# State-space recurrence: one product with C over two PSUM banks in place of two products over one bank each

**Profile.** The page is one execution under the profiler, slowest core; times in us unless marked ns, Lnnn a source line. Parts: engine busy times, 40 slices in busy tenths (PEclk is TensorE's granted clock), DMA queues, the critical chain, the costliest instruction groups (busy, mean ns, idle before and its releaser), DMA issues. The chain is left out here.

```text
span 5737.1 us, 79616 instructions
## 1 busy us (share of the span) xinstructions
PE 5081.1 (89%) x26068; PEld 3035.9 (53%) x26068; DVE 4318.9 (75%) x8753; ACT 2963.0 (52%) x6267; POOL 2975.0 (52%) x1603
## 2 busy tenths in 40 slices
PE   7778777777875699999999999999999999998876
PEld 2223232223221477777655666666665556666765
DVE  3999999999999688888333577777763338994279
ACT  4776776777776477777111355555541114442232
POOL 4999899989989555555111344444431110003733
PEclk9899999989997799999999999999999999999987
DMA  5665556655655222223112111111111134445755
GB/s 134 145 153 144 136 141 153 149 135 146 150 138 120 69 89 84 87 89 95 45 55 73 35 34 34 34 34 34 45 40 55 55 113 141 149 149 137 185 157 178
DMA packets 501470, 593.79 MB, mean 103 GB/s; under 512 B 59702, under 2 KB 380996, under 8 KB 496964
## 3 DMA queue, kind: packets, MB, share of 16 engines
q1 hardware_dynamic: 486756, 579.36, 36.9%
q10 hardware_dynamic: 2016, 7.34, 0.4%
q0 software_dynamic: 12288, 2.00, 0.3%
HBM read 425.05 MB, written 180.37 MB: 106 GB/s over the span
## 5 line engine op out<-in xcount | busy, mean ns | idle before, releaser
L654 POOL TENSOR_TENSOR db<-durep,brep 128x2048 f32<-128x2048 f32 x256 | 1160.5, 4533 | 188.1 <-DVE p_h L561 177.3
L513 ACT ACTIVATE p_h<-dlrep,am 128x512 f32<-128x512 f32 x1024 | 704.5, 691 | 195.8 <-DVE hh L572 170.7
L561 DVE TENSOR_TENSOR_SCAN p_h<-p_h,hlast,db 128x512 f32<-128x512 f32 x576 | 719.9, 1282 | 0.0
L1259 POOL TENSOR_TENSOR rn<-n,mhalf 128x16 f32<-128x16 f32 x128 | 374.9, 2929 | 642.8 <-DVE n L1196 642.7
L349 PE MATMUL p_acc<-hh,fold 128*32 128x512 f32 x2048 | 314.6, 690 | 341.9 <-DVE hh L572 340.7
L572 DVE TENSOR_TENSOR hh<-p_h,crep 128x512 f32<-128x512 f32 x768 | 519.6, 677 | 0.0
L1263 POOL TENSOR_TENSOR rot_cos<-rot_cos,rot_sin 128x1024 f32<-128x1024 f32 x128 | 301.9, 2358 | 220.9 <-DVE rot_sin L1186 220.9
L1635 POOL TENSOR_TENSOR grstd<-grstd,mhalf 128x4 f32<-128x4 f32 x32 | 32.6, 1018 | 737.6 <-DVE grstd L1552 737.5
L975 PE MATMUL p_o<-probT,v 128*64 128x128 f32 x4096 | 406.0, 279 | 6.0 <-DVE probT L1169 3.4
L1066 ACT ACTIVATE probT<-p_t 128x512 f32<-128x512 f32 x256 | 152.8, 597 | 482.0 <-PE p_t L962 482.0
L975 PEld LDWEIGHTS p_o<-probT,v 128*64 128x64 f32 x4096 | 344.1, 137 | 90.4 <-issue 70.6
(11 more groups left out here) (285 smaller groups left out, 11994.9 us busy)
## 6 DMA issues: line engine op xcount, KB each, us to landing
dlrep<-delta_rows SPq DMA_DIRECT2D x256, 256.0 KB
durep<-drive_rows SPq DMA_DIRECT2D x256, 256.0 KB
ew<-in_L_ffn_w SPq DMA_DIRECT2D x192, 176.0 KB
first_queries_keys<-qs SPq DMA_DIRECT2D x128, 256.0 KB, 2.1
qk<-first_queries_keys SPq DMA_DIRECT2D x64, 512.0 KB, 3.8
brep<-bc_rows SPq DMA_DIRECT2D x64, 256.0 KB
crep<-bc_rows SPq DMA_DIRECT2D x64, 256.0 KB
delta_rows<-dl SPq DMA_DIRECT2D x64, 256.0 KB
```

Source lines behind the costliest of these rows:

```text
L513: act.activation(p_h[:, (i % BANKS) * CH:(i % BANKS + 1) * CH], dlrep[use % 2][:, j], ACT.Exp, scale=am[:, q, j, g:g + 1]).then_inc(s_ex, 1)
L561: dve.tensor_tensor_scan(out=state, data0=bank, data1=db[s % 2][:, j], initial=0.0 if first else hlast[:, i % TILES:i % TILES + 1], op0=AL ...
L654: pool.tensor_tensor(out=db[s % 2][:], in0=durep[use % 2][:], in1=brep[c % 2][:, g:g + 1, :].to_broadcast([P, 4, CH]), op=ALU.mult).then_i ...
L1259: pool.tensor_tensor(out=rn[f % 2][:], in0=n2[f % 2][:], in1=mhalf[:], op=ALU.pow).then_inc(s_rn, 1)
```

**Starting point.**

| | before |
|---|---|
| median of 3 runs | 5740.58 us (5739.33 to 5742.49) |
| span of the profiled execution | 5737.1 us |
| VectorE busy, whole span | 4318.9 us (75%) |
| ScalarE busy, whole span | 2963.0 us (52%) |
| GpSimd busy, whole span | 2975.0 us (52%) |
| TensorE busy, whole span | 5081.1 us (89%) |
| scans (L561), VectorE, into `p_h` with a carried state / into `hs` with one | 576 x 1282 ns / 192 x 1279 ns |
| products with C (L572), VectorE | 768 x 677 ns |
| exponentials (L513), ScalarE | 1024 x 691 ns |

**Reference program.**

```python
def step(h, inp):
    d_t, u_t, b_t, c_t = inp
    dA = jnp.exp(d_t[..., None] * A)
    h = dA * h + (d_t * u_t)[..., None] * b_t[:, None, :]
    y_t = jnp.einsum('bdn,bn->bd', h, c_t)
    return (h, y_t)
...
_, ys = jax.lax.scan(step, h0, xs)
y = jnp.transpose(ys, (1, 0, 2)) + u * D_param
y = y * (z * jax.nn.sigmoid(z))
return jnp.einsum('bld,ed->ble', y, out_proj_w)
```

**Modification.** Tile 1 keeps its own product. The products of tiles 2 and 3 become one instruction over two neighbouring banks (128 x 1024), with the row of C repeated by a broadcast; it is issued where the product of tile 3 stood, behind the first scan of the next step, and counts `s_hc` up by 2 when it ends. Scans, decays and all else stand as they did.

```diff
-            def weigh(i):
+            def weigh(i, n):
+
                 c, s, j = i // TILES, i // 4, i % 4
                 if s % STEPS == 0 and j == 1:
                     dve.wait_ge(s_bcr[c % 2], 128 * (c // 2 + 1))
                 if j == 1 and s > 1:
                     dve.wait_ge(s_ac, s - 1)
-                dve.wait_ge(s_sc, i + 1)
-                dve.tensor_tensor(out=hh[s % 2][:, j], in0=p_h[:, (i % BANKS) * CH:(i % BANKS + 1) * CH],
-                                  in1=crep[c % 2][:, s % NG], op=ALU.mult).then_inc(s_hc, 1)
+                dve.wait_ge(s_sc, i + n)
+                dve.tensor_tensor(out=hh[s % 2][:, j:j + n],
+                                  in0=p_h[:, j * CH:(j + n) * CH].rearrange("p (n t) -> p n t", n=n),
+                                  in1=crep[c % 2][:, s % NG:s % NG + 1, :].to_broadcast([P, n, CH]),
+                                  op=ALU.mult).then_inc(s_hc, n)
...
-                        if j > 0:
-                            weigh(i)
+                        if j == 1:
+                            weigh(i, 1)
+                        elif j == 3:
+                            weigh(i - 1, 2)
```

**After the run.** The kernel now needs 1.7% more time.

The changed kernel takes 5839.89 us (median of 4 runs, 5834.68 to 5840.14) against 5740.14 us before (4 runs): +99.75 us, a ratio of 1.0171 with a 95% interval of 1.0158 to 1.0184. The profiled executions have spans of 5737.1 us and 5838.2 us. From the start of the first scan to the start of the last the recurrence went from 1808.2 us (92.83 to 1901.08) to 1909.1 us (94.48 to 2003.55). So the whole loss, 100.8 us, lies there.

The account below looks back on a forecast made before the run. VectorE was taken to set the pace, waiting only where ScalarE brings a decay late. Stalls of 123 us more, less 8 us of saved starts, gave about +115 us: 5857 us, range 5825 to 5885.

Parts of the forecast that it names:

- The loop: Product, bank refills, ScalarE's other work, next first exponential, its scan: 3.70 us plus that work before, 5.07 after.
- F: ScalarE's other work in a step, between refills and next first exponential; up to 2.56 us free before, about 1.16 after.
- One reading: VectorE, where the change acts, waits only where ScalarE brings a decay late: 2.27 us at the SiLU step, 0.44 at another.
- The other way out: ScalarE catches up between heavy steps, stalls don't grow, only saved starts remain: about 5733 us; faster was given 0.05.
- The sum of the waits: VectorE's stalls for ScalarE per chunk go from about 5.3 to about 13.5 us: 8.2 more, in 15 chunks 123 us.
- The saved starts: One VectorE instruction start fewer per step, estimated at 0.03 us: -8 us over 256 steps.

**Why the prediction was right, and which terms were mis-sized.**

**The main cause.** The merged product stands where the fourth tile's product stood, so the third tile's PSUM bank comes free to ScalarE later than before, and together with the fourth's. ScalarE then has two refills to do behind it ahead of its other work, and brings the next first tile's decay late. VectorE's wait for that decay rose from 66.3 us in 43 places to 174.6 us in 103 places, +108.3 us against a loss of 100 us. With that release alone made later, in the old kernel with three separate products, the kernel took 5798.87 us; with the same merged product issued one scan earlier it took 5732.69 us, against 5740 before and 5839.89 after the change. So it is the time at which ScalarE gets the bank, not the instruction itself.

**The loop, right.** The prediction said: product, refills of its banks by ScalarE, ScalarE's other work F, next exponential and its scan make a loop of 3.70 + F before and 5.07 + F after, so F up to 2.56 us was free and 1.16 us stays free. At the step with SiLUs and table loads F is 4.82 us:

| kernel | free by the loop, us | wait it gives, us | wait measured, us |
|---|---|---|---|
| before | 2.56 | 2.26 | 2.27 |
| release alone made later | 1.75 | 3.07 | 3.08 |
| two separate products at the late place | 1.75 | 3.07 | 3.07 |
| changed kernel | 1.16 | 3.66 | 3.67 |

The agreement to 0.01 us is in part luck. The idle column leaves out some 0.09 us of each wait (3.67 us is 3.76 from start to start), and behind a refill a table load starts 0.08 us later than other work does (0.71 us from the refill's start, against 0.63), which the loop doesn't have either; here the two offset each other. Steps with 2.4 to 3.3 us of other work, which had waited 0.44 us at most in the chunk that the loop was read from, now wait 1.2 to 1.8 us there. Without table loads the loop gives 1.28, 1.60 and 1.93 us (F of 2.44, 2.76 and 3.09 us), and 1.19, 1.54 and 1.84 were recorded. At F = 3.27 us it gives 2.11, and 1.43 was recorded: VectorE's product with the gate (the summed output times the activated z, once in four steps) stands in that step and takes 0.60 us, which the loop left out.

One reading was too narrow: the prediction said that VectorE waits only where ScalarE is late, but before the change it also waited 20.5 us for TensorE ahead of the products with the gate. That wait hardly grew (23.4 us).

The other way out, that ScalarE would catch up between the heavy steps and 5733 us remain, did not come: there is nothing to catch up with, since ScalarE can't refill a bank ahead of the product that frees it; at the SiLU step it stood idle for 2.34 us until the merged product ended.

**The sum of the waits, sized too large.** Each F less the free time was summed over a chunk and taken 15 times. 8.2 us more for each of 15 chunks, 123 us, were forecast; 108 came, 7.2 for each. The number was read from one chunk, the first of a sequence, where the waits for ScalarE went from 4.98 to 13.94 us, 9.0 more. In the second chunk of a sequence 4.45 became 11.9 and in the last 3.30 became 7.8. From the second chunk on a scan starts from a carried state and holds VectorE for 1.18 us in place of 1.13, so ScalarE has more time in each step (the wait at the SiLU step is 3.49 there, not 3.67 us); in the last ScalarE saves no states, and it is 2.84. The sum was not what its own terms give, either: the listed F against 2.56 and 1.16 us make about 6.0 and 15.3 us per chunk, 9.3 more, not 5.3 and 13.5. With 9.3 for 15 chunks the forecast would have been some 5872 us, so that it came within 17 us of the result is in part luck. (The terms as written add up to 5856 us, one less than the 5857 forecast.)

**The saved starts, sized too small.** 8 us were forecast from half a scan's time for as many elements; the step fell from 6.26 to 6.19 us, which over 256 steps is 18 us. Two products side by side took 1.18 us and the merged one 1.11 to 1.12. Perfetto Trace Analysis in the Trainium skill (section Optimizing Scalar/DVE Operations) gives some 125 ns of access overhead for a VectorE instruction on PSUM. The 0.06 to 0.07 us that a merged start saved here, for a product that reads PSUM and SBUF and writes SBUF, are about half of that, and the measurement decides.

Both errors made the forecast too high. The measured terms, 108 us of waits, 3 more ahead of the product with the gate, an estimated 5 that the idle column leaves out (0.09 for each of 60 new waits), less 18, come to about 98 us. Measured in the recurrence: 100.8.

**What merging does at that place.** With two separate products where the merged one stands the kernel took 5784.04 us. So the later place costs 44 us, and the merging itself, which saves 15 to 18 us of VectorE's starts, costs 56 us more (50 and 51 us in the recurrence alone): with two instructions ScalarE goes on with the third bank 0.73 us after the pair begins, and its refills overlap the second product; with one it goes on 1.23 us after the start. Perfetto Trace Analysis in the Trainium skill (the same section, Optimizing Scalar/DVE Operations) says that grouping into larger operations can raise throughput if the engine is saturated, and that breaking instructions up may let work finish sooner where ScalarE or VectorE isn't saturated but causes bubbles on other engines. This case agrees with both: the undisturbed steps, in which VectorE never waits, got 0.07 us shorter by the merging, and at the SiLU step, where ScalarE idles until the product ends, breaking the merged product up cut VectorE's wait from 3.67 to 3.07 us.

**What to carry to other kernels.**

The merged product signals once, when both buffers are done (ScalarE went on 1.23 us after its start): before merging, ask who waits for the first buffer and how much of that engine's free time lies between the two releases. Write the loop through both engines with starts read from the timeline, for the steps with the most other work and not for the average, and for each kind of step or chunk; it gave most waits here to within 0.1 us. When other work is moved to a place where its engine idles, ask whether its inputs exist there: with ScalarE's other work moved between the refills of banks 1 and 2 and VectorE's program as changed, that work waited 209 us for TensorE, and the kernel took 5803.85 us, which gives back only 36 of 100 us.

**What the runs showed of the hardware that was not expected.**

A product that reads what the scan right ahead of it wrote starts 1.33 us behind that scan (1063.32 to 1064.65), where in the changed kernel another tile's scan, which doesn't read it, starts 1.13 us behind: 0.20 us of VectorE's time for the dependence, where 0.13 had been estimated. A scan with a carried start value held VectorE for 1.18 us and one that starts from zero for 1.13 (recorded lengths 1276 and 1215 ns).
